# Depthwise 3x3 convolutions of a window-attention block, moved wholly to TensorE

**Profile.** How to read it: one execution, slowest core, us unless ns; L and a number is a source line. 1 busy time by engine, 2 the same in 40 slices (tenths; PEclk the granted TensorE clock), 3 DMA queues, 4 the chain that set the end, 5 groups by cost and what they waited for, 6 DMA issues and landing times. The chain is left out here.

```text
span 277.9 us, 3864 instructions
## 1 busy us (share of the span) xinstructions
PE 222.4 (80%) x1457; PEld 126.8 (46%) x1457; DVE 212.5 (76%) x330; ACT 108.7 (39%) x183; POOL 109.9 (40%) x111
## 2 busy tenths in 40 slices
PE   0689938659557987778958996598998899999985
PEld 0365504426324744545533964264464476333321
DVE  0795899986995896997994959948877565777971
ACT  1456340723282158167183213441550715221121
POOL 6000295625673853963970927723760101000000
PEclk9968986959995599999995979689999999999999
DMA  7700000000000000000000000000010010111111
GB/s 246 259 0 1 2 0 0 1 0 2 0 0 2 0 1 2 1 0 2 2 0 0 2 0 0 0 2 0 4 39 0 2 40 0 38 38 38 38 38 38
DMA packets 4699, 5.83 MB, mean 21 GB/s; under 512 B 295, under 2 KB 4391, under 8 KB 4682
## 3 DMA queue, kind: packets, MB, share of 16 engines
q1 hardware_dynamic: 4496, 4.71, 5.0%
q10 hardware_dynamic: 186, 0.89, 0.8%
HBM read 3.50 MB, written 2.10 MB: 20 GB/s over the span
## 5 line engine op out<-in xcount | busy, mean ns | idle before, releaser
L897 DVE SCALAR_TENSOR_TENSOR acc<-xp,dwf,acc 128x528 f32<-128x528 f32 x91 | 92.1, 1012 | 12.4 <-POOL acc L377 6.1
L615 PE MATMUL ps<-x,w1t 128*128 128x512 f32 x64 | 38.7, 736 | 15.2 <-DVE x L916 15.1
L337 POOL TENSOR_TENSOR t<-sq,tqk 128x1280 f32<-128x1280 f32 x8 | 23.4, 2920 | 44.5 <-ACT sq L460 44.5
L602 PE MATMUL ps<-xp,diag 128*128 128x512 f32 x66 | 33.3, 629 | 9.4 <-ACT xp L417 9.3
L445 ACT ACTIVATE hid<-ps,wts 128x512 f32<-128x512 f32 x32 | 21.1, 689 | 23.9 <-PE ps L615 23.7
L621 PE MATMUL ps<-hid,w2t 128*64 128x512 f32 x64 | 25.7, 688 | 3.6 <-ACT hid L445 3.6
L351 POOL TENSOR_TENSOR s<-s 128x640 f32<-128x640 f32 x8 | 13.7, 1714 | 37.1 <-ACT s L466 37.1
L615 PEld LDWEIGHTS ps<-x,w1t 128*128 128x128 f32 x64 | 12.8, 223 | 32.9 <-DVE x L916 22.5
L369 POOL TENSOR_SCALAR vmt<-vbot,cst 128x128 f32<-128x128 f32 x48 | 25.4, 547 | 0.0
L359 POOL TENSOR_SCALAR vmb<-vband,cst 128x512 f32<-128x512 f32 x24 | 23.7, 1002 | 3.1 <-PE ps L671 3.1
L429 ACT ACTIVATE acc<-xp,wts,dwf 128x528 f32<-128x528 f32 x16 | 13.3, 828 | 27.9 <-DVE xp L1020 27.7
(11 more groups left out here) (149 smaller groups left out, 350.4 us busy)
## 6 DMA issues: line engine op xcount, KB each, us to landing
xin<-in_x SPq DMA_DIRECT2D x8, 256.0 KB, 7.5
out<-xin SPq DMA_DIRECT2D x8, 256.0 KB, 2.1
cst<-in_consts ACTq DMA_DIRECT2D x1, 625.0 KB, 5.7
wts<-in_weights SPq DMA_DIRECT2D x1, 504.5 KB, 5.6
fmband<-in_s ACTq DMA_DIRECT2D x1, 245.0 KB
```

The lines of the kernel that those rows point to most:

```text
L337: eng.tensor_tensor(t3[:, g % 2, :, :], sq[:, :, :], tqk[:, g % 2, :, :], ALU.mult).then_inc(t3_ready, 1)
L602: last = eng.matmul(dw_bank(m), diag[:, MOST[0] * s + i, :], shifted(m, tap), start=(i == 0), stop=(i == len(taps) - 1))
L615: eng.matmul(bank(P_H + a), w1t[:, s, a, :], x1[:, m % 2, :], start=True, stop=True).then_inc(h_ps, 1)
L897: step.mark(eng.scalar_tensor_tensor(a, tap_rows(m, k), w, a, ALU.mult, ALU.add))
```

**Starting point.**

| what | before |
|---|---|
| time, median of 2 runs | 279.71 us (276.91 to 282.52) |
| the profiled execution's own time, its span | 279.73 us, 277.9 us |
| granted TensorE clock, mean | 0.908 of full speed |
| busy: PE, PEld, DVE, ACT, POOL | 222.4, 126.8, 212.5, 108.7, 109.9 us |
| instructions on PE, DVE, ACT, POOL | 1457, 330, 183, 111 |

**Task.**

```python
def _forward(x, ...):
    x = x + _conv_bn(x, dw0_w, dw0_s, dw0_b, groups=C)          # depthwise 3x3, scale, bias
    x = x + _ffn(x, f0_w1, f0_s1, f0_b1, f0_w2, f0_s2, f0_b2)   # 64 -> 128 -> relu -> 64
    x = x + _windowed_attn(x, wq, wkv, pos, scale_p, dwc_w, dwc_b, proj_w, proj_b)
    x = x + _conv_bn(x, dw1_w, dw1_s, dw1_b, groups=C)
    x = x + _ffn(x, f1_w1, f1_s1, f1_b1, f1_w2, f1_s2, f1_b2)
    return x
```

**Modification.** The input of a convolution is laid on 96 partitions: 32 channels, three copies, shifted by a row of pixels. A matmul with a 96 x 32 matrix then sums the three taps of one column shift; three such passes (column shifts 0, -1, +1) make the nine taps. Four matmuls of 32 output columns, one for each 32 output partitions, make a pass. The first convolution's input comes so from memory (three loads a group, ring of three); the second's is written to x3 by VectorE and copied by twelve DMAs into the same ring. ScalarE takes the result out with the bias. The second half's attention work starts a slot earlier, and the second convolutions of the last slots are issued one slot ahead.

```diff
-    PE_TAPS = [TAP_ORDER[:k] for k in (2, 3, 1, 1, 1, 2, 1, 1, 3, 3, 1, 2, 3, 3, 3, 3)]
-    POOLED = [3, 4, 10, 11]
+    x_v = x.rearrange("(g i) (e c) h w -> g c (i e) (h w)", i=2 * GP, e=2)
+        xr = sb("xr", 96, RING, 2 * TILES, GAP)
+        x3 = sb("x3", 128, 2, GP, GAP)
+        dwst = sb("dwst", 96, 2, 2, 3, 32)
...
+            def load(m):
+                if m == 0:
+                    eng.wait_ge(xr_zero, 2)
+                if m >= RING:
+                    eng.wait_ge(dw_ps, m - RING + 1)
+                at = xr[:, m % RING, :, :]
+                eng.dma_start(at[32:64, :, 0:PX], x_v[m]).then_inc(xr_in[m % RING], 16)
+                eng.dma_start(at[0:32, :, HW:PX], x_v[m][:, :, 0:PX - HW]).then_inc(xr_in[m % RING], 16)
+                eng.dma_start(at[64:96, :, 0:PX - HW], x_v[m][:, :, HW:PX]).then_inc(xr_in[m % RING], 16)
+            def spread(m):
+                g = m - NG
+                eng.wait_ge(x3_ready, g + 1)
+                eng.wait_ge(dw_ps, m - RING + 1)
+                at = xr[:, m % RING, :, :].rearrange("p (t j) n -> p t (j n)", j=GP)
+                n = GP * GAP
+                for tile in range(TILES):
+                    src = x3[32 * tile:32 * tile + 32, g % 2, :, :].rearrange("p j n -> p (j n)")
+                    eng.dma_start(at[32:64, tile, 0:n], src).then_inc(xr_in[m % RING], 16)
+                    eng.dma_start(at[0:32, tile, HW:n], src[:, 0:n - HW]).then_inc(xr_in[m % RING], 16)
+                    eng.dma_start(at[64:96, tile, 0:n - HW], src[:, HW:n]).then_inc(xr_in[m % RING], 16)
...
+            def widened(m):                      # ScalarE, in place of start_acc and combine
+                s = m // NG
+                eng.wait_ge(dw_ps, m + 1)
+                if m >= 2:
+                    eng.wait_ge(res_ready, m - 1)
+                eng.activation(x1[:, m % 2, :], dw_bank(m), ACT.Identity, bias=ww(f"dw{s}b")).then_inc(x1_ready, 1)
...
             def conv(m):                         # TensorE
-                for i, tap in enumerate(taps):
-                    last = eng.matmul(dw_bank(m), diag[:, MOST[0] * s + i, :], shifted(m, tap), start=(i == 0), stop=(i == len(taps) - 1))
+                eng.wait_ge(xr_in[m % RING], loads(m))
...
+                for dx in (0, -1, 1):
+                    for tile in range(TILES):
+                        dst = dw_bank(m)[32 * tile:32 * tile + 32].rearrange("p (r w) -> p r w", w=HW)
+                        last = eng.matmul(dst[:, :, max(-dx, 0):HW - max(dx, 0)], dwst[:, s, tile % 2, dx + 1, :],
+                                          taps_of(m, tile, dx), start=(dx == 0), stop=(dx == 1))
                 last.then_inc(dw_ps, 1)
...
-            for n in range(NG + 2, SLOTS):
-                c = n + 1 - NG
+            conv(LATE)                           # LATE = NG + 2, LEAD = 2
+            for n in range(LATE, SLOTS):
+                c = n + LEAD - NG
                 if c < NG:
                     turn_fm(c)
-                conv(n)
+                if n + 1 < SLOTS:
+                    conv(n + 1)
+                ffn1(n)
                 if c < NG:
                     project(c)
-                ffn1(n)
                 ffn2(n)
...
-                step.mark(eng.scalar_tensor_tensor(a, tap_rows(m, k), w, a, ALU.mult, ALU.add))    # tap, VectorE
...
             def attended(g):                     # VectorE
-                for j in range(GP):
-                    last = eng.scalar_tensor_tensor(padded(m)[:, j], ...)
+                if g == 0:
+                    eng.wait_ge(zeroed, 1)
+                else:
+                    eng.wait_ge(xr_in[(m - 2) % RING], loads(m - 2))
+                eng.scalar_tensor_tensor(x3[:, g % 2, :, 0:PX], project_bank(g).rearrange("p (j n) -> p j n", j=GP),
+                                         projc[:, 0:1], x2[:, g, :].rearrange("p (j n) -> p j n", j=GP),
+                                         ALU.add, ALU.add).then_inc(x3_ready, 1)
```

More of the change, by code:

```diff
@@ L43 @@
 TC = 2 * C
-PITCH = HW + 1
-PROWS = 2 * HW + 1
-PADDED = 3 + (PROWS + 2) * PITCH
+GAP = PX + HW
+RING = 3
+TILES = 4
 EPS = 1e-6
-CONSTS = [("ident", 128), ("mask_band", 128), ("mask_bot", 128), ("head_mask", NH),
+CONSTS = [("ident", 128), ("eye3", 32), ("mask_band", 128), ("mask_bot", 128), ("head_mask", NH),
           ("win_band", 3), ("win_bot", 6), ("pos_sel", 256), ("pad_sum", 96), ("pad_of", 256), ("s1", WR * 35)]
-WEIGHTS = [("dw0w", 9), ("dw0s", 1), ("dw0b", 1), ("dw1w", 9), ("dw1s", 1), ("dw1b", 1),
+WEIGHTS = [("dw0w", 6), ("dw0s", 2), ("dw0b", 1), ("dw1w", 6), ("dw1s", 2), ("dw1b", 1),
            ("f0b1", 1), ("f0s1", 1), ("f0b2", 1), ("f0s2", 1), ("f1b1", 1), ("f1s1", 1), ("f1b2", 1), ("f1s2", 1),
@@ L78, in shape_constants @@
     put("ident")[:] = np.eye(128)
+    put("eye3")[0:96] = np.tile(np.eye(32), (3, 1))
     tok = np.arange(128)
@@ L135, in window_block_kernel @@
 def window_block_kernel(nc, x, weights, consts, s2_in, out):
-    TAP_ORDER = [0, 2, 6, 8]
-    PE_TAPS = [TAP_ORDER[:k] for k in (2, 3, 1, 1, 1, 2, 1, 1, 3, 3, 1, 2, 3, 3, 3, 3)]
-    TAPS = [[t for t in range(9) if t not in PE_TAPS[m]] for m in range(2 * NG)]
-    POOLED = [3, 4, 10, 11]
[L144 to L150, removed]
+    x_v = x.rearrange("(g i) (e c) h w -> g c (i e) (h w)", i=2 * GP, e=2)
     out_v = out.rearrange("(g j a) c h w -> g (a c) j (h w)", j=GP, a=2)
@@ L186, in window_block_kernel @@
         x2 = sb("x2", 128, NG, GC)
-        dwf = sb("dwf", 128, 2, 9)
-        diag = sb("diag", 128, sum(MOST), 128)
+        dwr = sb("dwr", 96, 2, 2, 3)
+        dwst = sb("dwst", 96, 2, 2, 3, 32)
         w1t = sb("w1t", 128, 2, 2, 128)
@@ L221, in window_block_kernel @@
         kv = sb("kv", 128, 18, C)
-        tapx = sb("tapx", 128, PROWS * HW)
         den = sb("den", 128, 5, 40)
@@ L238, in window_block_kernel @@
         w_in, c_in, s2_arrived = sem("w_in"), sem("c_in"), sem("s2_arrived")
-        x_in = [sem(f"x_in{g}") for g in range(NG)]
-        zeroed = sem("zeroed")
-        xp_ready, dw_ps, x1_ready = sem("xp_ready"), sem("dw_ps"), sem("x1_ready")
+        xr_in = [sem(f"xr_in{k}") for k in range(RING)]
+        zeroed, xr_zero = sem("zeroed"), sem("xr_zero")
+        x3_ready, dw_ps, x1_ready = sem("x3_ready"), sem("dw_ps"), sem("x1_ready")
         h_ps, h_ready, f_ps, res_ready = sem("h_ps"), sem("h_ready"), sem("f_ps"), sem("res_ready")
@@ L256, in window_block_kernel @@
         pos_ps, pads_ps, matrix_ps = sem("pos_ps"), sem("pads_ps"), sem("matrix_ps")
-        acc_added, tap_product = sem("acc_added"), sem("tap_product")
-        folded, acc_started = sem("folded"), sem("acc_started")
         rows_ready, pos_read, projc_read = sem("rows_ready"), sem("pos_read"), sem("projc_read")
-        abs_ready, u_ready, scaled, diag_ready, blocks = sem("abs_ready"), sem("u_ready"), sem("scaled"), sem("diag_ready"), sem("blocks")
+        abs_ready, u_ready, scaled, taps_ready, blocks = sem("abs_ready"), sem("u_ready"), sem("scaled"), sem("taps_ready"), sem("blocks")
         inv_ready, pos_ready, e_ready = sem("inv_ready"), sem("pos_ready"), sem("e_ready")
         pad_ratio, pads_focused, set_up, bottom_matrix = sem("pad_ratio"), sem("pads_focused"), sem("set_up"), sem("bottom_matrix")
-        dve_step = sem("dve_step")
-        FM_SLOTS = {4: [0], 5: [1, 2], 6: [3, 4], 8: [5], 9: [6, 7], 10: [8, 9]}
+        dve_step, pads_taken = sem("dve_step"), sem("pads_taken")
+        FM_SLOTS = {4: [0, 1], 5: [2, 3, 4], 8: [5, 6], 9: [7, 8, 9]}
         MATRIX_BANK = [1, 2, 6, 7]
-        FM_BANK = [1, 1, 2, 1, 2, 1, 1, 2, 3, 4]
+        FM_BANK = [1, 2, 1, 2, 1, 1, 2, 1, 2, 1]
         FM_PARTS = [2, 0, 1, 3, 4, 0, 2, 3, 1, 4]
-        MIXED = NG + 2
         SLOTS = 2 * NG
+        LATE = NG + 2
+        LEAD = 2
+        DW_BANK = [0] * LATE + [7, 0, 5, 6, 7, 0]
         def chunk(c):
@@ L281, in dw_bank, with bank_before, loads, taps_of @@
         def dw_bank(m):
-            return bank(7 if m >= MIXED and m % 2 == 0 else P_DW)
+            return bank(DW_BANK[m])
+        def bank_before(m):
+            return max((k for k in range(m) if DW_BANK[k] == DW_BANK[m]), default=-1)
         def turn_bank(g):
-            return bank(1 if g < 4 else 3 + g % 2)
+            return bank(1 if g < 4 else 3)
         def project_bank(g):
-            return bank(2 if g < 4 else 5 + g % 2)
+            return bank(2 if g < 4 else 4)
+        def loads(m):
+            return 16 * sum(3 if k < NG else 3 * TILES for k in range(m % RING, m + 1, RING))
         block = ctx.enter_context(nc.Block())
[L292 to L308, removed]
+        def taps_of(m, tile, dx):
+            v = xr[:, m % RING, :, 0:PX]
+            v = v.rearrange("p (j t) n -> p t j n", j=GP) if m < NG else v.rearrange("p (t j) n -> p t j n", j=GP)
+            v = v[:, tile].rearrange("p j (h w) -> p j h w", w=HW)
+            return v[:, :, :, max(dx, 0):HW + min(dx, 0)]
         @block.sync
@@ L312, in _, with store @@
```

(268 more changed lines are left out.)

27 lines of the change are left out of this document (removed).

**Estimate beforehand.** The prediction took VectorE and TensorE in turn to bound the kernel. Gains at start-up, around 36 to 60 us and from 60 to 200 us, minus the x3 copies, gave about 27 us less: 253 us, range 239 to 269.

**Effect.** New time over old: 1.093, so slower.

The kernel became slower: 307.2 us (median of 11 runs, 302.12 to 308.29) against 281.82 us for the kernel before (10 runs, 276.75 to 283.57); the ratio is 1.093, with a 95% interval of 1.080 to 1.106. Runs of one kernel fall into a faster and a slower state some 2% apart; the ratios with an interval compare the faster runs alone, the medians take all. The profiled execution after took 304.05 us, its span is 302.3 us, 24.4 us more than the span before.

A forecast was written before the change was run, and what follows sets the result against it.

The forecast's parts named there:

- The price of the last slots: Last four slots with attention: x3's twelve DMAs lie between projection and next convolution, little matmul work hiding them; 4 to 8 us lost.
- The start: Start-up: seven taps and an addition leave VectorE's chain, 6 us less.
- Slots 1 and 2: The slot around 36 to 60 us, VectorE busy 23.38 of 24.00 us: loses some nine taps, 8 us less.
- The middle: From 60 to 200 us: TensorE's work some 103 us at full clock, 125 us instead of 140, so 15 to 18 us less.
- Four narrow matmuls at once: Convolution on TensorE: four 32-column matmuls run together, so three passes take 2.7 us a slot.
- The way to the other side: Convolutions: only two narrow matmuls run at once, 2.6 us more in each of 16 slots, about 294 us; slower had chance 0.09.
- The sum: Whole kernel: all terms together about 27 us less, giving 253 us; faster by over 2% had chance 0.87.

**Why the prediction was wrong.**

The prediction was 253 us (239 to 269), faster; measured were 307.2 us, slower by 9.3%. **The main cause is the loop that the copying of x3 closes in the last slots.** There the convolution that waits for one group's copies stands ahead of the next group's projection in TensorE's order, and the copies are twelve DMAs issued in a row: TensorE waited 8.1 to 9.0 us in each of four slots, 34.0 us in all, and the convolutions behind the waits ran wholly or mostly at half clock. With the projection put ahead of the waiting convolution, and every DMA and matmul kept, the last slots (from slot 10 to the end) took 51.9 us instead of 87.8 us and the kernel 271.7 us, by the ratio 2.1% faster than before the change (95% interval 1.1 to 3.2%).

- **The price of the last slots: the step that failed.** The prediction saw the mechanism (the copies lie between a projection and the next convolution, with little work to hide them) and put it at 4 to 8 us in all. The stretch from slot 10 to the end grew from 53.2 to 87.8 us. Three things were wrong in the term. It took the time of the copies, 6.3 us, from bytes, three times a store of 256 KB; measured were 9.0 us from the first issue to the convolution, and the row is set by the number of DMAs, 0.63 us each. With half of them on a second queue, bytes unchanged, the waits fell to 4.7 to 5.4 us and the kernel took 292.2 us. Then it counted once what happens in four slots in a row, although each slot waits for the copies that the slot before has started: four times its own 6.3 us would have been 25 us, which leaves 4 to 7 us of the 29 to 32 us of gains that it counted, and four times the 9.0 us measured is more than all of them. And it had no term for the clock. With extra matmuls that filled the waits the late convolutions went from 4.6 to 5.1 us back to 2.68 us and the kernel took 295.6 us: about 11 us are the clock's.
- **The start: wrong sign.** Predicted were 6 us less, because seven taps (six by the trace) leave VectorE; the first projections came 5.4 us later. VectorE was not what the start waited for, in the kernel before either: there TensorE was busy 15.96 of the 17.06 us ahead of the first projections, and VectorE waited 1.39 us for TensorE ahead of the first residual. The first convolution stands first in TensorE's order and waited until its input had landed, so it started at 13.10 us instead of 9.27 us, ran mostly at half clock (4.92 us), and the set-up matmuls queued behind it. With it moved behind them the first projections started at 27.45 us instead of 31.68 us.
- **Slots 1 and 2: about right.** Predicted were 8 us less for some nine taps (the trace has seven from 36 to 60 us), measured 6.5 us: the 5.21 us that TensorE had waited for VectorE ahead of slot 2's ffn1 are gone.
- **The middle: right, once the moved work is counted.** Predicted were 15 to 18 us less up to 200 us; up to slot 10 it is 9.0 us. But the change also moved the last two window convolutions (1.04 and 3.66 us before), one group's turn and projection (about 1.7 us) and slot 10's own convolution (1.10 us) ahead of slot 10: with these 7.5 us the same work became some 16 us cheaper, an estimate from the two timelines. TensorE is the limit there, as predicted, and near full clock (0.97 and 1.00). The prediction's 103 us for TensorE's work at full clock should have been 100 us by the clocks it read (0.87 and 0.90).
- **Four narrow matmuls at once: right.** Three passes take 2.68 us, as assumed (2.7 us). The way to the other side that was named, only two at once with 294 us, did not happen; the slower time came by another way.
- **The sum.** The terms add up to 21 to 28 us less; the "about 27" of the forecast is their upper end.

**What to carry to other kernels.**

When work moves from an engine to a copy, draw the loop that the copy closes, with the issue order of the engine that waits: a wait placed ahead of the work that starts the next copy is paid in every turn, and here the order was cheaper to change than the copy. Price a row of DMAs by their number as well as their bytes, and multiply by the turns. An idle gap on TensorE can be paid a second time, in the clock of the matmuls behind it: here 11 us on top of 34 us of waits.

**What the runs showed of the hardware.**

**Issuing one DMA of 66 to 68 KB between partitions took 0.59 us of SyncE's queue, 0.63 us from one to the next, longer than one of 240 KB from memory (0.45 us).** The 256 KB store behind the row took 0.58 us: the time did not go with the bytes. A load of 240 KB in the changed kernel:

```profile
90.45 0.45 SPq L308 DMA_DIRECT2D xr<-in_x  x1
```

During the wait for the row of twelve the 16 engines were not full: the DMA share was 0.46. The stretches of the wait, of the convolution behind it, and of the ffn1, projection and ffn2 after that, in the changed kernel:

```profile
222.80:230.92 8.12, 0.00 (x1) 0.00 (x1) 0.74 (x2) 0.00 (x0) 0.00 (x0) 0.69 0.46 114
230.92:236.05 5.13, 5.13 (x25) 1.06 (x25) 0.00 (x0) 0.00 (x0) 0.00 (x0) 0.50 0.09 31
236.05:241.40 5.35, 5.35 (x11) 1.84 (x10) 0.75 (x1) 2.06 (x3) 0.00 (x0) 0.67 0.00 0
```

The granted clock fell during the idle stretch (0.69 on its mean) and was 0.50, the 1.2 GHz level, for the whole convolution. With the wait filled it stayed at 1.00, the 2.4 GHz level, in both:

```profile
226.40:234.71 8.31, 7.93 (x21) 3.28 (x19) 0.94 (x2) 0.00 (x0) 0.00 (x0) 1.00 0.45 111
234.71:237.31 2.60, 2.60 (x24) 0.67 (x24) 0.00 (x0) 0.00 (x0) 0.00 (x0) 1.00 0.17 61
```

**A VectorE operation on 40 elements a partition took 2.77 us where the same one had taken 0.20 us.** After the change it falls under a long operation of GpSimd, and ends when that ends (timeline of the changed kernel):

```profile
88.98 2.90 POOL L354 TENSOR_TENSOR t<-sq,tqk 128x1280 f32<-128x1280 f32 x1 [0.88 <-ACT sq L431]
89.16 2.77 DVE L902 TENSOR_TENSOR den<-den,foc 128x40 f32<-128x40 f32 x1
```

The same operation in the kernel before:

```profile
83.14 0.20 DVE L993 TENSOR_TENSOR den<-den,foc 128x40 f32<-128x40 f32 x1
```

Over eight groups it went from 3.4 to 16.5 us (median of one 0.20 us before, 2.18 us after). That it cost little in the middle is argued, from TensorE being busy 100.58 of 105.00 us there. In slot 1 of the changed kernel a like operation, under a GpSimd operation from 38.07 to 40.96 us, stood ahead of the residual that TensorE then waited 3.81 us for:

```profile
38.09 2.95 DVE L1005 TENSOR_TENSOR padr<-padr,padrhs 32x64 f32<-32x64 f32 x1
...
46.20 3.78 PE L583 MATMUL ps<-wqk_bd,x 128*128 128x256 f32 x8 [3.81 <-DVE x L833]
```

The Trainium skill (SBUF — State Buffer, Who interferes with whom) has VectorE and GpSimd share one pair of ports under an exclusive lock; the two end times, 91.88 and 91.93 us, agree with that.
